# The last h kept in PSUM, and a final stage that runs block by block

**Profiler page.** How to read it: one execution, slowest core, us unless ns; L and a number is a source line. 1 busy time by engine, 2 the same in 40 slices (tenths; PEclk the granted TensorE clock), 3 DMA queues, 4 the chain that set the end, 5 groups by cost and what they waited for, 6 DMA issues and landing times.

```text
span 123.1 us, 2769 instructions; the slowest of 8 cores (120.7 to 123.1 us)
## 1 busy us (share of the span) xinstructions
PE 98.2 (80%) x964; PEld 80.6 (65%) x964; DVE 90.6 (74%) x221; ACT 81.7 (66%) x170; POOL 71.8 (58%) x80
## 2 busy tenths in 40 slices
PE   6940998497899999999967899979999989885100
PEld 6930985376579589579846899957886868643000
DVE  0028596799798965769659835669799998999892
ACT  4002332849747668448999599997989898777720
POOL 7005569869928707035080004987399999998580
PEclk9998559999999999999999999999999999999955
DMA  2899999999999999973000000000000000000005
GB/s 58 169 285 282 336 298 216 234 230 189 154 174 164 176 182 177 184 140 66 7 0 0 5 0 0 5 0 3 0 0 0 5 3 0 0 5 0 3 0 170
DMA packets 6302, 12.07 MB, mean 98 GB/s; under 512 B 272, under 2 KB 2960, under 8 KB 6160
## 3 DMA queue, kind: packets, MB, share of 16 engines
q0 software_dynamic: 2256, 5.51, 28.2%
q1 hardware_dynamic: 3088, 5.24, 14.6%
q10 hardware_dynamic: 944, 1.14, 3.7%
HBM read 16.87 MB, written 0.52 MB: 141 GB/s over the span
## 4 chain that ended last, share of the span: by engine, by line
PE 30%; POOL 25%; DVE 14%; issue 13%; ACT 10%; DMA 6%; POOLq 0%; DVEq 0%; ACTq 0%
POOL ysum L382 11%; PE bank L1119 7%; PE bank L1027 6%; DMA x_rows<-x 6%; PE bank L991 5%; PE bank L1216 5%; PE bank L1054 4%; DVE bn L688 3%; POOL h L388 3%; POOL x_rows L323 2%; DVE xnT L713 2%; POOL x_mul L360 2%; PE bank L1192 2%; DVE ysum L973 1%; DVE ysum_apart L764 1%
## 5 line engine op out<-in xcount | busy, mean ns | idle before, releaser
L382 POOL TENSOR_TENSOR ysum<-ysum,y_part 128x1024 f32<-128x1024 f32 (+1 forms) x13 | 26.7, 2057 | 13.2 <-ACT y_part L528 12.3
L764 DVE SCALAR_TENSOR_TENSOR g<-bank,gate_dq,g 128x256 f32<-128x256 f32 x37 | 17.7, 478 | 7.8 <-PE bank L1119 4.6
L1119 PE MATMUL bank<-xnT,gate 128*128 128x256 f16 x112 | 21.3, 272 | 2.0 <-DVE u L764 0.8
L1119 PE MATMUL bank<-xnT,up 128*128 128x256 f16 x112 | 21.4, 272 | 0.0
L528 ACT ACTIVATE y_part<-bank,down_dq 128x256 f32<-128x256 f32 x44 | 18.2, 492 | 2.2 <-PE bank L1119 2.2
L1119 PE MATMUL bank<-h,down 128*128 128x256 f16 x112 | 16.1, 272 | 2.3 <-DVE h L947 1.5
L764 DVE SCALAR_TENSOR_TENSOR u<-bank,up_dq,u 128x256 f32<-128x256 f32 x37 | 17.6, 475 | 0.0
L688 DVE BATCH_NORM_STATS2 bn<-x_rows 128x6 f32<-128x512 f32 x16 | 10.1, 681 | 8.4 <-DMA x_rows<-x 8.4
L1027 PE MATMUL bank<-xnT,wqkv 128*128 128x256 f16 (+1 forms) x72 | 12.7, 326 | 2.6 <-POOL wqkv L338 1.7
L991 PE MATMUL bank<-ident,x_rows 128*128 128x128 f32 x64 | 9.6, 295 | 6.1 <-POOL x_rows L323 6.0
L1119 PEld LDWEIGHTS bank<-h,down 128*128 128x128 f16 x112 | 10.3, 97 | 5.6 <-DVE u L764 1.6
(11 more groups left out here) (124 smaller groups left out, 196.2 us busy)
## 6 DMA issues: line engine op xcount, KB each, us to landing
x_rows<-x SPq DMA_DIRECT2D x3, 1024.0 KB, 19.3
down<-down_q POOLq DMA_DIRECT2D x1, 1792.0 KB, 40.1
gate<-gate_q POOLq DMA_DIRECT2D x1, 1280.0 KB, 23.1
up<-up_q POOLq DMA_DIRECT2D x1, 1280.0 KB, 30.5
x_rows<-x SPq DMA_DIRECT2D x2, 512.0 KB, 9.5
wqkv<-wqkv ACTq DMA_DIRECT2D x1, 768.0 KB, 10.0
x_res<-xT SPq DMA_DIRECT2D x1, 512.0 KB, 27.2
gate<-gate_q POOLq DMA_DIRECT2D x1, 512.0 KB, 13.3
```

The source lines that it names most:

```text
L382: nc.gpsimd.tensor_tensor(ysum[:, js[0]:], ysum[:, js[0]:], y_part[:, tile % Y_RING, js[0]:], ALU.add).then_inc(s["y_added"], 1)
L764: nc.vector.scalar_tensor_tensor(dst, ffn_out(item), scale, dst, ALU.mult, ALU.add).then_inc(s["dve_drained"], 1)
L1119: last = nc.tensor.matmul(ffn_out(item), w, moving, start=(part == 0), stop=(part == 1))
```

**Old kernel.**

- time, median of 3 runs: 124.46 us
- profiled execution: its time / span of its slowest core: 124.94 us / 123.1 us
- spans of the 8 cores: 120.7 to 123.1 us
- busy over the span: PE, DVE, ACT, POOL: 80%, 74%, 66%, 58%
- one VectorE drain of 128x256 from PSUM (L764), mean: 478 ns
- one attention block stored by ScalarE (L627), mean: 578 ns
- stores of the output, issue to landing: 2.2 us (256 KB, ACT's queue), 2.1 us (128 KB, SP's queue)

**Computes.**

```python
def attn(x, Wqkv, bqkv, Wo, bo):              # one head, d = 128
    q, k, v = split(x @ Wqkv + bqkv, 3)
    return softmax(q @ k.T / sqrt(128)) @ v @ Wo + bo

def ffn(x):                                    # int4 weights with a scale for each group of 128 inputs
    return (silu(x @ Wg.T) * (x @ Wu.T)) @ Wd.T

xn = layernorm(x)                              # x: 2048 x 512, inner size 1792
out = x + attn(xn) * silu(ffn(xn))
```

**Patch.**

- The last pair's h is written over its silu in the PSUM bank instead of into `h32`, and `h_hi` and `h_lo` read it there. The silu of half 1 waits for `h_lo` of half 0.
- `h_lo` of half 0 moves ahead of VectorE's two drains of down tile 9.
- ScalarE stores attention block 0 between `h_hi` of half 0 and the silu of half 1; it stood with blocks 1 and 2 later.
- The final silu of blocks 2 and 3 goes to PSUM banks 6 and 7, where VectorE multiplies it in place and reads it for the last addition. ScalarE waits for all attention blocks before block 2.
- GpSimd runs blocks 0 and 1 one by one, and ScalarE issues a store for each; the output goes out in 4 stores in place of 3.

```diff
--- before.py
+++ after.py
@@ -259,6 +259,10 @@
 
             return silu_ps.rearrange("p (b r) -> p b r", r=OWN) if u else silu32[:]
 
+        def last_silu_at(j):
+
+            return ysum[:, j, :] if j in POOL_LAST else bank[6 + j % 2][:, 0:OWN]
+
         def scores_of(kp):
 
             return score_ps[kp % S_RING].rearrange("p (k q) -> p k q", q=OWN)
@@ -300,7 +304,7 @@
             for n, j in enumerate(DVE_LAST):
                 sp.wait_ge(s["final_ready"], n + 1)
                 sp.dma_start(outv[:, j, :], x_res[:, j, :]).then_inc(s["out_stored"], 16)
-            sp.wait_ge(s["out_stored"], 16 * (1 + len(DVE_LAST)))
+            sp.wait_ge(s["out_stored"], 16 * HT)
 
         @block.gpsimd
         def _(pool):
@@ -441,14 +445,14 @@
                         add_y(tile)
 
             pool.wait_ge(s["residual_landed"], 16)
-            j0, j1 = POOL_LAST[0], POOL_LAST[-1] + 1
-            pool.wait_ge(s["final_silu"], j1)
-            pool.wait_ge(s["attn_stored"], j1)
-            nc.gpsimd.tensor_tensor(ysum[:, j0:j1], ysum[:, j0:j1], attnT[:, j0:j1], ALU.mult
-                                    ).then_inc(s["final_pool_scaled"], 1)
-            pool.wait_ge(s["final_pool_scaled"], 1)
-            nc.gpsimd.tensor_tensor(x_res[:, j0:j1], ysum[:, j0:j1], x_res[:, j0:j1], ALU.add
-                                    ).then_inc(s["final_pool_ready"], 1)
+            for n, j in enumerate(POOL_LAST):
+                pool.wait_ge(s["final_silu"], j + 1)
+                pool.wait_ge(s["attn_stored"], j + 1)
+                nc.gpsimd.tensor_tensor(ysum[:, j, :], ysum[:, j, :], attnT[:, j, :], ALU.mult
+                                        ).then_inc(s["final_pool_scaled"], 1)
+                pool.wait_ge(s["final_pool_scaled"], n + 1)
+                nc.gpsimd.tensor_tensor(x_res[:, j, :], ysum[:, j, :], x_res[:, j, :], ALU.add
+                                        ).then_inc(s["final_pool_ready"], 1)
 
         @block.scalar
         def _(act):
@@ -633,13 +637,15 @@
             def last_silu(b):
                 act.wait_ge(*drained(("g", 2 * u_last + b, HT - 1)))
                 act.wait_ge(s["h_ready"], u_last)
+                if b:
+                    act.wait_ge(s["last_h_lo_ready"], b)
                 nc.scalar.activation(silu_of(u_last)[:, b], g32[:, u_last % G_RING, b], ACT.Silu
                                      ).then_inc(s["silu_done"], 1)
 
             def last_h_hi(b):
                 act.wait_ge(s["h_ready"], u_last + b + 1)
                 act.wait_ge(*produced(("y", 2 * (u_last - H_RING) + 1, HT - 1)))
-                nc.scalar.activation(h16[:, u_last % H_RING, 0, b], h32[:, u_last % 2, b], ACT.Copy
+                nc.scalar.activation(h16[:, u_last % H_RING, 0, b], silu_of(u_last)[:, b], ACT.Copy
                                      ).then_inc(s["h_hi_ready"], 1)
 
             for u in range(MAIN, len(FFN_STEPS)):
@@ -657,19 +663,22 @@
                     o_hi()
                 if u == u_last:
                     last_h_hi(0)
+                    store_attention(0)
                     last_silu(1)
                 if u == u_last + 1:
-                    for j in range(HT - 1):
+                    for j in range(1, HT - 1):
                         store_attention(j)
             store_attention(HT - 1)
 
             for j in range(HT):
                 act.wait_ge(*drained(("y", OT - 1, j)))
-                nc.scalar.activation(ysum[:, j, :], ysum[:, j, :], ACT.Silu).then_inc(s["final_silu"], 1)
-
-            j0, j1 = POOL_LAST[0], POOL_LAST[-1] + 1
-            act.wait_ge(s["final_pool_ready"], 1)
-            act.dma_start(outv[:, j0:j1, :], x_res[:, j0:j1, :]).then_inc(s["out_stored"], 16)
+                if j == DVE_LAST[0]:
+                    act.wait_ge(s["attn_stored"], HT)
+                nc.scalar.activation(last_silu_at(j), ysum[:, j, :], ACT.Silu).then_inc(s["final_silu"], 1)
+
+            for n, j in enumerate(POOL_LAST):
+                act.wait_ge(s["final_pool_ready"], n + 1)
+                act.dma_start(outv[:, j, :], x_res[:, j, :]).then_inc(s["out_stored"], 16)
 
         @block.vector
         def _(dve):
@@ -938,13 +947,12 @@
             def make_last_h(b):
                 dve.wait_ge(s["silu_done"], u_last + b + 1)
                 dve.wait_ge(*drained(("u", 2 * u_last + b, HT - 1)))
-                dve.wait_ge(s["h_lo_ready"], u_last - 1)
-                nc.vector.tensor_tensor(h32[:, u_last % 2, b], silu_of(u_last)[:, b], u32[:, u_last % G_RING, b],
+                nc.vector.tensor_tensor(silu_of(u_last)[:, b], silu_of(u_last)[:, b], u32[:, u_last % G_RING, b],
                                         ALU.mult).then_inc(s["h_ready"], 1)
 
             def last_h_lo(b):
                 dve.wait_ge(s["h_hi_ready"], u_last + b + 1)
-                nc.vector.tensor_tensor(h16[:, u_last % H_RING, 1, b], h32[:, u_last % 2, b],
+                nc.vector.tensor_tensor(h16[:, u_last % H_RING, 1, b], silu_of(u_last)[:, b],
                                         h16[:, u_last % H_RING, 0, b], ALU.subtract
                                         ).then_inc(s["last_h_lo_ready"], 1)
 
@@ -958,23 +966,24 @@
                         split_o()
                     if u == u_last and n == 9:
                         make_last_h(0)
+                    if u == u_last and n == 12:
+                        last_h_lo(0)
                     if u == u_last + 1 and n == 2:
                         last_h_lo(1)
                     accumulate(item)
                     if item == ("y", APART_Y[-1], 1):
                         join_y()
                 if u == u_last:
-                    last_h_lo(0)
                     make_last_h(1)
 
             for n, j in enumerate(DVE_LAST):
                 dve.wait_ge(s["final_silu"], j + 1)
                 dve.wait_ge(s["attn_stored"], j + 1)
-                nc.vector.tensor_tensor(ysum[:, j, :], ysum[:, j, :], attnT[:, j, :], ALU.mult
+                nc.vector.tensor_tensor(last_silu_at(j), last_silu_at(j), attnT[:, j, :], ALU.mult
                                         ).then_inc(s["final_scaled"], 1)
                 dve.wait_ge(s["residual_landed"], 16)
                 dve.wait_ge(s["final_scaled"], n + 1)
-                nc.vector.tensor_tensor(x_res[:, j, :], ysum[:, j, :], x_res[:, j, :], ALU.add
+                nc.vector.tensor_tensor(x_res[:, j, :], last_silu_at(j), x_res[:, j, :], ALU.add
                                         ).then_inc(s["final_ready"], 1)
 
         @block.tensor
```

**Forecast.** The end was taken as bound by a chain through VectorE from last h to a store; -1.6 to -1.8 us, 0.55 of it from the last h, gave 122.75 us, between 122.0 and 123.7 us in 8 cases of 10.

**Outcome.** Faster: a run takes 1.7% less time than it did.

The changed kernel takes 122.53 us (median of 4 runs, 122.42 to 122.56) beside 124.56 us for the kernel before (124.36 to 124.9): 2.03 us less by the medians, and a ratio of 0.983 with a 95% interval of 0.980 to 0.986. The profiled execution took 122.56 us and its slowest core, core 0, has a span of 120.8 us.

A forecast was written before the change was run, and what follows sets the result against it.

The forecast's parts named there:

- A VectorE operation of 128x256 takes 0.41 us beside a busy GpSimd if one input is in PSUM, and about 1.25 us if both are in SBUF: Last h and final stage: 0.41 us with one input in PSUM, 1.28 or 1.25 us with both in SBUF.
- The last h brings 0.55 us up to the final silus: Last h through the down products: final silus start at about 115.5 instead of 116.08; 0.55 us carried.
- a wait for its high part: Low part of half 0 in the last h: waits about 0.1 us for its high part.
- a short low part in an earlier place: Half 0's low part shrinks from 1.28 to 0.41 us, before the tile-9 drains; half 1's comes about 0.6 us earlier.
- VectorE's last operation 10.9 us after that multiply (118.6 against 107.70), and GpSimd then last, at 11.5 us: Final stage: VectorE's four operations end near 118.6 instead of 120.83; GpSimd, now last, ends near 119.2.
- GpSimd's four operations: Final stage: four of 0.73 us with short gaps, from about 116.0 to near 119.2.
- The last store lands in about 2.1 us as before: End of kernel: the last store issues about 1.6 us earlier and lands in about 2.1 us, as before.
- The sum, 1.6 to 1.8 us less: Whole kernel: -1.6 to -1.8 us, of which 0.55 comes from the last h.
- The other side, a low part that stays slow in PSUM and delays half 1: PSUM input does not free VectorE; tile-9 drains also delayed; about 124.9 us; slower by over 0.3%: chance 0.05.

**Why the prediction was right, and where its sizes were off.**

The main cause of the measured 2.0 us: VectorE's operations at the end are no longer held up by GpSimd, because one of their inputs now lies in PSUM. The change made the tail of the kernel 1.97 us shorter; the tail runs from the start of VectorE's multiply that makes h of half 0 to the end of the span, as a median of the eight cores. With the new order and stores kept, but those inputs put back into SBUF, 1.51 us of the 1.97 were lost again; the time was then 0.998 of the kernel before (95% interval 0.995 to 1.000).

- *A VectorE operation of 128x256 takes 0.41 us beside a busy GpSimd if one input is in PSUM, and about 1.25 us if both are in SBUF.* Right. All such operations of the changed tail took 0.41 to 0.43 us; with the final silus alone back in SBUF three of the four final operations took 0.76 to 0.94 us and the tail grew by 0.76 us. So the 1.25 us are no fixed price: they were taken beside GpSimd operations of 128x512, the 0.76 to 0.94 beside operations of 128x256. With GpSimd writing zeros instead of reading, operations with two SBUF inputs took 0.42 or 0.43 us as well.
- *The last h brings 0.55 us up to the final silus.* The mechanism held, the size was too small: 0.74 us. The low part of half 1 came 0.89 us earlier (3.73 us after the multiply of half 0's h instead of 4.62), nearly the 1.28 - 0.41 = 0.87 us by which the low part of half 0 shrank. I had taken 0.1 us off for a wait for its high part, which the trace does not show, and had put the 0.77 us that are left at 0.6 and then 0.55 without a reason. Of the 0.89 us, about 0.15 us went back: the join of the two partial sums, both in SBUF, met GpSimd's additions and took 0.85 us, where it took 0.69 in the kernel before:

```profile
114.40 0.69 DVE L932 TENSOR_TENSOR ysum<-ysum,ysum_apart 128x512 f32<-128x512 f32 x1
```

- *The reason named for it, a short low part in an earlier place.* Right, and it takes both. With the new order and its waits, but h in SBUF, the final silus started no earlier: the low part of half 1 then met an addition of GpSimd and took 1.06 us. That it took 0.41 us in the kernel before was luck of the order there, as it started only about 0.09 us before such an addition ended. With h in PSUM and the old order they started 0.15 us earlier: the silu of half 1 goes to the bank that holds h of half 0, the program makes it wait for the low part of half 0, and that started 0.8 us later than in the new order.
- *VectorE's last operation 10.9 us after that multiply (118.6 against 107.70), and GpSimd then last, at 11.5 us.* Right in order: 10.68 and 11.21 us, and GpSimd was last on every core. GpSimd's four operations took 3.01 us from first start to last end, where I had 3.2 (116.0 to 119.2), and started 0.11 us sooner because the last h gained more.
- *The last store lands in about 2.1 us as before.* It held: from the last operation to the end of the span it is 2.19 us, and was 2.23 before. But it held only because the split into blocks leaves a 128 KB store last, and I had put down nothing for that. With GpSimd's two blocks in one piece and one 256 KB store, GpSimd ended at the same point and the tail was 0.41 us longer.
- *The sum, 1.6 to 1.8 us less.* It was 1.97 us by the tails and 2.03 by the medians of the times. The too small term for the last h explains 0.2 us, the shorter row of GpSimd operations 0.1 us.

The other side, a low part that stays slow in PSUM and delays half 1, did not happen. What the earlier store of one attention block does by itself was not tried.

**What to carry to other kernels.**

When a VectorE operation on two SBUF tensors takes three times as long as its twin, look for a GpSimd operation that ends shortly before it does. Here, moving one of its inputs to a free PSUM bank freed it without moving any work. The bank brings waits of its own into the program, so what else is written there has to be ordered again: here the placement gave 0.15 us in the old order and 0.74 us in the new one. At the very end of a kernel the size of the last store counts, not only the moment at which it is issued: here 128 KB in place of 256 KB was worth 0.41 us.

**What the runs showed of the hardware.**

- A held-up VectorE operation does not wait for GpSimd and then run its full 0.42 us: in the last 20 us of all traces of this case, on every core, each held-up one of 128x256 ended 0.28 or 0.29 us behind the end of the GpSimd operation that was running when it started (117.46 to 117.74 with GpSimd's final blocks one by one, 117.44 to 117.72 with both at once). One that started less than 0.1 us before GpSimd's end took its usual 0.41 to 0.43 us.
- GpSimd pays less when it comes second: its 128x256 operations grew from 0.73 to between 0.78 and 0.90 us beside VectorE operations with two SBUF inputs, and not at all beside those with one input in PSUM.
- A GpSimd fill of 128x1024 beside VectorE operations with two SBUF inputs slowed neither: the fill took 0.95 us, against 0.99 us for one at the start of the kernel with VectorE idle, and the VectorE operations 0.42 or 0.43 us.
